# VectorE's order in a fused attention's heads: gate parts, pair sums, states and output additions interleaved anew

## What was changed

VectorE's instructions are the same and stand in another order. The pair's sums are cut into `sums` (U2, U3) and `more_sums` (c22 and U2 + P5), with the states between them in the query/key pair. The square's addition leaves `gate`. The gate's high part goes ahead of the gate pair's sums, the low part stays behind them. In step 3 the first output addition goes ahead of the square's addition and of the decay. Apart from that, the plain gate products (the first head's and the last one's) go by input blocks over both halves instead of half by half, and in the last group GpSimd's split of the next pair's first weights waits for the first two blocks only.

```diff
--- before.py
+++ after.py
@@ -387,12 +387,14 @@
                 p = 6 * g + i
                 pool.wait_ge(s("s4"), p + 1)
                 if plain_ahead:
-                    pool.wait_ge(s("plain_done"), 2)
+                    pool.wait_ge(s("plain_began"), 2)
                 elif not (isinstance(p, int) and p == 0):
                     pool.wait_ge(s("p7"), p)
                 take_wait(nc, top, p)
                 both(w_h[:, 0:A12], w_l[:, 0:A12], raw[:, 0:A12], "wx_ready", "wx_hi", p)
-                if not plain_ahead and not (isinstance(p, int) and p == 0):
+                if plain_ahead:
+                    pool.wait_ge(s("plain_done"), 2)
+                elif not (isinstance(p, int) and p == 0):
                     pool.wait_ge(s("p4"), p)
                 take_wait(nc, top, p)
                 both(w_h[:, A12:WP], w_l[:, A12:WP], raw[:, A12:WP], "wy_ready", "wy_hi", p)
@@ -625,7 +627,7 @@
             nc.vector.memset(acc[:, :, :], 0.0).then_inc(s("dve_const"), 1)
             dve.wait_ge(s("dve_const"), 4)
 
-            def sums(p, n, u1, to22, sq_free):
+            def sums(p, u1, sq_free):
 
                 dve.wait_ge(s("e1"), p + 1)
                 dve.wait_ge(s("p6"), p + 1)
@@ -635,6 +637,9 @@
                 dve.wait_ge(s("u2"), p + 1)
                 dve.wait_ge(s("p7"), p + 1)
                 nc.vector.tensor_tensor(U3, C21, U2, ALU.add).then_inc(s("u3"), 1)
+
+            def more_sums(p, n, to22):
+
                 dve.wait_ge(s("u3"), p + 1)
                 dve.wait_ge(s("p5"), p + 1)
                 if not (isinstance(n, int) and n == 0):
@@ -671,29 +676,36 @@
                 dve.wait_ge(s("squared"), n)
                 nc.vector.scalar_tensor_tensor(out=TH[jp][:, :], in0=TH[jp][:, :], scalar=1.0, in1=SC,
                                                op0=ALU.add, op1=ALU.mult).then_inc(s("gated"), 1)
+
+            def add_square(n):
+
+                dve.wait_ge(s("squared"), n)
                 if not (isinstance(n, int) and n == 1):
                     dve.wait_ge(s("sq_added"), n - 1)
                 nc.vector.tensor_tensor(sq_sum[:, :], sq_sum[:, :], sq, ALU.add).then_inc(s("sq_added"), 1)
 
-            def gate_parts(n, jp, pairs):
+            def gate_high(n, jp, pairs):
 
                 nwcol = nw_half[:, n - 1:n] if isinstance(n, int) else nw_half[:, bass.ds(n - 1, 1)]
                 dve.wait_ge(s("gated"), n)
                 if jp % 2 == 0 and not (isinstance(pairs, int) and pairs == 0):
                     dve.wait_ge(s("out_done"), 4 * pairs)
                 nc.vector.tensor_scalar(g_h[:, jp % 2, :], TH[jp][:, :], nwcol, None, ALU.mult).then_inc(s("g_hi"), 1)
+
+            def gate_low(n, jp):
+
+                nwcol = nw_half[:, n - 1:n] if isinstance(n, int) else nw_half[:, bass.ds(n - 1, 1)]
                 dve.wait_ge(s("g_hi"), n)
                 nc.vector.scalar_tensor_tensor(out=g_l[:, jp % 2, :], in0=TH[jp][:, :], scalar=nwcol,
                                                in1=g_h[:, jp % 2, :], op0=ALU.mult, op1=ALU.subtract
                                                ).then_inc(s("g_ready"), 1)
 
-            def add_out(pair):
-                if not (isinstance(pair, int) and pair == 0):
+            def add_out(pair, i):
+                if i == 0 and not (isinstance(pair, int) and pair == 0):
                     dve.wait_ge(s("out_added"), 4 * pair)
-                for i in range(4):
-                    dve.wait_ge(s("out_done"), 4 * pair + i + 1)
-                    a = acc[:, 2 * i:2 * i + 2, :].rearrange("p a b -> p (a b)")
-                    nc.vector.tensor_tensor(a, a, UNIT[i % 2], ALU.add).then_inc(s("out_added"), 1)
+                dve.wait_ge(s("out_done"), 4 * pair + i + 1)
+                a = acc[:, 2 * i:2 * i + 2, :].rearrange("p a b -> p (a b)")
+                nc.vector.tensor_tensor(a, a, UNIT[i % 2], ALU.add).then_inc(s("out_added"), 1)
 
             def decay(n, g, j):
                 dve.wait_ge(s("q_ready"), n + 1)
@@ -707,28 +719,39 @@
                 jp = (j - 1) % G4
                 p = qk_pair(g, j, last)
                 start = first and j == 0
-                sums(p, n, U1_QK, kT[:, X2], n - 1)
+                sums(p, U1_QK, n - 1)
                 if not start:
                     states(n, jp)
+                more_sums(p, n, kT[:, X2])
                 last_sums(p, n, U1_QK, qT[:, X1], qT[:, X2], kT[:, X1])
                 if not start:
                     gate(n, jp, 2 * g + (1, 1, 2, 2)[j])
+                if j == 3:
+                    add_out(2 * g, 0)
+                if not start:
+                    add_square(n)
+                if not start and j < 3:
+                    gate_high(n, jp, 2 * g)
                 if j == 1 or (j == 2 and not last):
                     pg = g_pair(g, j)
                     one, two = (TH[1], TH[2]) if j == 1 else (TH[3], TH[0])
-                    sums(pg, n, U1_G, two[:, X2], n)
+                    sums(pg, U1_G, n)
+                    more_sums(pg, n, two[:, X2])
                 if not start and j < 3:
-                    gate_parts(n, jp, 2 * g)
+                    gate_low(n, jp)
                 if j == 1 or (j == 2 and not last):
                     dve.wait_ge(s("g_ready"), n)
                     last_sums(pg, n, U1_G, one[:, X1], one[:, X2], two[:, X1])
                     dve.wait_ge(s("c11"), pg + 1)
                 decay(n, g, j)
                 if j == 3:
-                    add_out(2 * g)
-                    gate_parts(n, jp, 2 * g + 1)
+                    for i in (1, 2, 3):
+                        add_out(2 * g, i)
+                    gate_high(n, jp, 2 * g + 1)
+                    gate_low(n, jp)
                 if j == 0 and not first:
-                    add_out(2 * g - 1)
+                    for i in range(4):
+                        add_out(2 * g - 1, i)
                 dve.wait_ge(s("keys_turned"), n + 1)
                 nc.vector.tensor_scalar(k_nat[:, :, :].rearrange("p c d -> p (c d)"), TU,
                                         cst[:, j % 2, 2 * P:2 * P + 1], None, ALU.mult
@@ -747,8 +770,11 @@
                 step(NG - 1, j, False, True)
             states(H0, G4 - 1)
             gate(H0, G4 - 1, 2 * NG + 1)
-            gate_parts(H0, G4 - 1, None)
-            add_out(2 * NG - 1)
+            add_square(H0)
+            gate_high(H0, G4 - 1, None)
+            gate_low(H0, G4 - 1)
+            for i in range(4):
+                add_out(2 * NG - 1, i)
 
             dve.wait_ge(s("sq_summed"), 1)
             nc.vector.tensor_scalar(ms[:, :], SC[:, 0:NT], 1.0 / (H0 * DH0), EPS, ALU.mult, ALU.add
@@ -803,13 +829,14 @@
 
                 return [(s("out_added"), count - 1), (s("out_added"), count)]
 
-            def plain(a_h, a_l, at, done):
-
-                for half, out in enumerate((C11, C12)):
-                    q = slice(half * BANK, (half + 1) * BANK)
-                    for k in range(KT):
-                        w = slice(at[k], at[k] + P)
+            def plain(a_h, a_l, at):
+
+                for k in range(KT):
+                    for half, out in enumerate((C11, C12)):
+                        q, w = slice(half * BANK, (half + 1) * BANK), slice(at[k], at[k] + P)
                         last = mm3(nc, out, a_h[:, w], a_l[:, w], xh_h[:, k, q], xh_l[:, k, q], k == 0, k == KT - 1)
+                    if k == 1:
+                        last.then_inc(s("plain_began"), 1)
                 last.then_inc(s("plain_done"), 1)
 
             def project_v(t, bank, parts=range(KT)):
@@ -910,7 +937,7 @@
                     pe.wait_ge(s("wy_ready"), p + 2)
                     for wait in after_pair(p + 1):
                         pe.wait_ge(*wait)
-                    plain(w_h, w_l, [A11, A11 + P, A12, A12 + P], 2)
+                    plain(w_h, w_l, [A11, A11 + P, A12, A12 + P])
                 if j == 3:
                     output_pair(2 * g, after_pair(p + 1))
                 score(n, start)
@@ -939,7 +966,7 @@
                 project_v(TO[i], i % 4).then_inc(s("v_made"), 1)
             pe.wait_ge(s("wg0_split"), 1)
             pe.wait_ge(s("v_first"), 7)
-            plain(o_h[:, 0, :], o_l[:, 0, :], [0, P, 2 * P, 3 * P], 1)
+            plain(o_h[:, 0, :], o_l[:, 0, :], [0, P, 2 * P, 3 * P])
             pe.wait_ge(s("t_lo"), 4)
             for j in range(G4):
                 step(0, j, True, False)
```

## The computation

```python
qkv = silu(hidden_states @ qkv_w.T)                    # q, k, v of 32 heads x 128
def step(kv, blk):                                     # one block of rows of one head
    cq, ck, cv = blk
    scores = einsum('bhnd,bhmd->bhnm', cq, ck) * diag_decay
    intra = einsum('bhnm,bhmd->bhnd', scores, cv)
    inter = einsum('bhnd,bhde->bhne', cq * q_decay, kv)
    kv_next = kv * block_decay + einsum('bhnd,bhne->bhde', ck * k_decay, cv)
    return (kv_next, intra + inter)
xf = xf * rsqrt(mean(xf * xf, axis=-1) + EPS)          # xf: all heads' outputs, 4096 wide
gate = sigmoid(hidden_states @ gate_w.T)
x = x + (gate * (norm_w * xf)) @ out_w.T
```

## The kernel as it stood

| | before |
|---|---|
| median of three runs | 1972.66 us |
| profiled execution | 1974.55 us, span 1972.8 us |
| TensorE matmul busy | 1857.7 us (94%) |
| VectorE busy | 1132.6 us (57%) |
| GpSimd busy | 972.2 us (49%) |
| ScalarE busy | 475.8 us (24%) |
| mean granted TensorE clock | 0.966 of full speed |

### One profiled run, no edit

The page is one execution under the profiler, slowest core; times in us unless marked ns, Lnnn a source line. Parts: engine busy times, 40 slices in busy tenths (PEclk is TensorE's granted clock), DMA queues, the critical chain, the costliest instruction groups (busy, mean ns, idle before and its releaser), DMA issues. The chain is left out here.

```text
span 1972.8 us, 27473 instructions
## 1 busy us (share of the span) xinstructions
PE 1857.7 (94%) x10157; PEld 1453.4 (74%) x10157; DVE 1132.6 (57%) x1940; ACT 475.8 (24%) x623; POOL 972.2 (49%) x1147
## 2 busy tenths in 40 slices
PE   6999999999999999999999679998899999988999
PEld 5788888888888888888888558886664444456887
DVE  6674674773856747747737543313667888625601
ACT  4211211211211112112112020002414666643200
POOL 5676655755746646557535245544721221234432
PEclk9999999999999999999999879999976999989999
DMA  2111111111111111111101112201033333011112
GB/s 98 46 55 51 44 40 45 43 49 39 43 40 45 48 40 43 35 45 48 48 14 53 43 45 81 84 24 50 22 65 54 53 58 57 8 33 44 49 48 70
DMA packets 50502, 93.57 MB, mean 47 GB/s; under 512 B 8753, under 2 KB 13489, under 8 KB 50033
## 3 DMA queue, kind: packets, MB, share of 16 engines
q1 hardware_dynamic: 49776, 91.13, 16.9%
q10 hardware_dynamic: 640, 1.31, 0.4%
HBM read 76.15 MB, written 2.10 MB: 40 GB/s over the span
## 5 line engine op out<-in xcount | busy, mean ns | idle before, releaser
L366 POOL TENSOR_TENSOR a_w_l<-a_raw,a_w_h 128x1024 fp32r<-128x1024 f32 x96 | 217.8, 2269 | 8.0
L696 DVE TENSOR_TENSOR x<-x,a_ps 128x1024 f32<-128x1024 f32 x64 | 77.3, 1217 | 183.9 <-PE a_ps L165 183.9
L1546 ACT ACTIVATE a_pr<-a_ps 128x1024 f32<-128x1024 f32 (+1 forms) x192 | 153.2, 811 | 88.4 <-PE a_ps L1753 71.5
L1496 POOL TENSOR_SCALAR_AFFINE_SELECT a_pr<-a_pr 128x256 f32<-128x256 f32 x128 | 52.0, 406 | 215.0 <-ACT a_pr L1546 213.3
L1773 PE MATMUL a_ps<-a_K,a_Q 64*128 64x512 f32 (+2 forms) x384 | 137.0, 455 | 11.2 <-DVE a_mx L1652 8.8
L165 PE MATMUL a_ps<-a_tt_h,a_w_l 128*128 128x512 f32 x376 | 147.0, 391 | 0.0
L163 PE MATMUL a_ps<-a_tt_h,a_w_h 128*128 128x512 f32 x376 | 146.5, 390 | 0.0
L164 PE MATMUL a_ps<-a_tt_l,a_w_h 128*128 128x512 f32 x376 | 146.4, 389 | 0.0
L72 POOL TENSOR_TENSOR tick<-neg_half 128x1 f32<-128x1 f32 x120 | 26.4, 220 | 231.6 <-PE a_ps L165 223.0
L1648 DVE CUSTOM_DVE_ANT_0 a_masked<-a_ps,a_mask 128x384 bf16<-128x384 f32 (+3 forms) x256 | 115.1, 486 | 34.1 <-PE a_ps L1773 32.7
L163 PE MATMUL a_ps<-xh_h,a_w_h 128*128 128x512 f32 x290 | 120.0, 414 | 12.1 <-DVE a_th L648 8.4
(11 more groups left out here) (246 smaller groups left out, 4786.4 us busy)
## 6 DMA issues: line engine op xcount, KB each, us to landing
a_raw<-in_a_wpair SPq DMA_DIRECT2D x96, 256.0 KB, 2.6
f_raw<-in_f_w SPq DMA_DIRECT2D x33, 320.0 KB, 2.9
a_raw_s<-in_a_wout SPq DMA_DIRECT2D x32, 256.0 KB, 2.9
f_raw<-in_f_w SPq DMA_DIRECT2D x32, 256.0 KB, 2.6
a_raw_s<-in_a_wv SPq DMA_DIRECT2D x28, 256.0 KB, 2.6
a_cst<-in_a_cst SPq DMA_DIRECT2D x32, 129.0 KB
a_Q<-a_q_h SPq DMA_DIRECT2D x64, 64.0 KB
a_K<-a_k_h SPq DMA_DIRECT2D x54, 64.0 KB
```

Of the source, the lines that this page charges most:

```text
L366: nc.gpsimd.tensor_tensor(to_l, src, to_h, ALU.subtract).then_inc(s(done), 1)
L696: nc.vector.tensor_tensor(a, a, UNIT[i % 2], ALU.add).then_inc(s("out_added"), 1)
L1496: nc.gpsimd.affine_select(tri, tri, [[0, 2], [1, P]], ALU.is_ge, 0.0, base=0, channel_multiplier=-1).then_inc(s("selected"), 1)
L1546: nc.scalar.activation(pr[n % SLOTS][:, 2 * i:2 * i + 2, 0:width], S[at % 2][:, :, skip:skip + width], ACT.Exp, scale=0.25).then_inc(s("sc ...
```

## Measured

Change in run time: -1.2%.

The changed kernel takes 1950.43 us (median of four runs, 1949.02 to 1953.18); the kernel before, with one more run beside it, took 1973.82 us (median of four). The ratio is 0.9877, 95% interval 0.9861 to 0.9894.

The account below looks back on a forecast made before the run. TensorE, busy nearly throughout, was taken to bound the first attention, so only its waits could be won. 13 us (c11) + 7 us (output units) = 20 us off 1972.66, some given back: 1953.5 us, range 1948 to 1963.

Parts of the forecast that it names:

- The wait for c11: First attention: fifteen times a query/key pair's first product waits for the preceding gate pair's c11 addition; 0.87 us each, 13 us.
- How c11 came earlier: VectorE, gate pair: high part stays 2.54 us, first sum about 1.8 us late, c11 still about 1.2 us earlier.
- The prediction's other branch: VectorE, gate pair: if the high part runs faster than 2.54 us ahead of the sums, c11 comes earlier still.
- the 1.8 us of slack: TensorE's products p3 and p4, two and three products later, have about the 1.8 us by which the first sum is late.
- The output units: First attention: eight times an output pair's third unit waits for the first one's addition; moving that wins about 7 of 7.4 us.
- The second addition: Output pair: VectorE's second output addition, now behind the square's and the decay's operations, just comes in time for the fourth unit.
- The states ahead of the pair's last two sums: Query/key pair: the states' new place makes c11 later by under 1 us, which falls into slack.
- The last gate by input blocks: Last gate: counted as nothing, because GpSimd began that split right behind its own weight sums, not behind the gate.
- The strongest way to the other side: High part slowed beside GpSimd, late u2 holds p3 over 1.5 us in fifteen gate pairs, fourth output unit waits: about 1977 us.
- some given back: Whole kernel: part of the 20 us sum is lost again, leaving 1953.5 us from 1972.66; no place named.

## Review

### Why the prediction was right

It forecast 1953.5 us (1948 to 1963), about 19 us less than before, from two of TensorE's waits for VectorE. The measured time is 1950.43 us, and the two waits are the cause: with the gate's high part put back alone the kernel took 1962.01 us, with the first output addition put back alone 1960.54 us, with both put back 1972.96 us, which is 1.001 of the kernel before (0.9997 to 1.0023). With everything else of the change undone instead it took 1947.04 us. The six middle groups (the loop), where the granted clock was 1.00 in every execution, show it most cleanly: 809.76 us before and 793.24 after, 803.41 with the high part put back, 799.52 with the addition put back, 809.95 with both, and the same 793.24 with everything else undone.

- **The wait for c11, forecast at 13 us: about 12.** Fifteen times the first product of the next query/key pair waited until VectorE had freed its bank with the gate pair's c11 addition. The prediction priced it by the distance between starts of TensorE's instructions, 2.57 us with the wait against 1.70 without, and not by the recorded wait of 0.62. Putting the high part back cost 10.17 us for the loop's twelve steps, 0.85 each. The three steps outside the loop lost less than 0.87: the first products of successive query/key pairs stood 27.35 and 27.22 us apart in the first group and stand 26.74 and 26.78 apart after, 0.61 and 0.44 us less; the last group's one such step is 0.7 us shorter.
- **How c11 came earlier: the amount was right, the way partly.** The prediction kept the high part at its 2.54 us, made the gate pair's first sum late by 1.8 us and let c11 come 1.2 us sooner. In the trace the high part takes 1.23 us in its new place, the first sum is late by only 0.38 us (4.85 us behind the gate pair's first matmul, 4.47 before), and the low part, which stays behind the sums, swells from 1.88 to 3.40 us. Both parts together take 4.63 us where they took 4.42. The prediction's other branch, that c11 comes earlier still if the high part runs faster in its new place, so fails: what the high part saved, the low part lost again. What c11 gained, 1.05 us against the scores, is the idle time that the high part filled: 0.69 + 0.68 us before, 0.32 after. Of these 1.05 us 0.87 were needed to lift the wait. Whether TensorE's products p3 and p4 have the 1.8 us of slack that were claimed for them was not put to the test.
- **The output units, forecast at 7 us: about 9.** The third unit of an output pair waited for VectorE's addition of the first, which stood behind the square's addition and the decay. This term was undersized, because it was taken from the recorded waits (7.4 us in all). The starts in step 3 of one group show more: 953.33 to 954.52 us before, 1.19 against the steady 0.23, so 0.96 where the record says 0.80. Putting the addition back cost 6.28 us in the loop's six groups (1.05 each, of which 0.09 stay unexplained) and 2.44 us in the first group; in the last group the same distance shrank by 0.41.
- **The second addition "just comes in time" for the fourth unit.** It does: it ends 0.23 us before that unit's first matmul.
- **The states ahead of the pair's last two sums, forecast to cost nothing.** c11 of the query/key pair starts 5.47 us behind TensorE's first state update of that step, where it was 4.70, so 0.77 us later, and TensorE waits for nothing there.
- **The last gate by input blocks, forecast at 0.** TensorE's wait for the split of the next weights is 2.9 us after and 3.0 before. The reason given holds too: the split started within 0.1 us of the end of GpSimd's own weight sum in both.
- **The strongest way to the other side, 1977 us.** It needed the high part, slowed beside GpSimd, to hold back u2 by over 1.5 us. The high part took 1.23 us there and not 2.54, and the slowing fell on the low part, for which TensorE has no wait on record in the loop.
- **What the sum doesn't hold.** The first attention is 21.3 us shorter by the trace, the profiled span 23.6 us. The second attention, whose instructions are the same, took 3.4 us less and the other stages together 1.1 us more. Over the six profiled executions of the changed kernel, the kernel before and the four experiments the second attention took between 402.8 and 410.2 us, with the granted clock beginning to fall sooner or later. That the timed medians' 23.4 us hold some of the same is likely, but was not shown run by run.
- **What was luck.** The c11 term was 1 us too large and the output term 2 us too small, so the misses partly cancel in the sum, 20 us against the 21 that the two waits gave. The deduction to 19 ("some given back") rested on no row, and no run shows any of it given back.

### What to carry to other kernels

Where one engine is nearly always busy, list its few waits, and price each by the distance between starts with and without the wait: the recorded idle time was 0.62 for a loss of 0.87 us and 0.80 for one of 0.96. Then look in the releasing engine's stream for work that stands ahead of the awaited operation and could fill an idle moment earlier, or could stand behind it; no operation has to become faster. Undo each moved piece alone: here two moves carried the loop's whole gain, 10.2 and 6.3 us, and the states' new place carried nothing. Compare a stretch that ran at the same granted clock in every execution; single totals here held up to 7 us of scatter from other stages.

### What the runs showed of the hardware

The gate's two parts, one splitting operation of VectorE for the high bits and one for the rest, changed their durations with their place and hardly their sum (4.42 us before, 4.63 after). The traces put this down to GpSimd, which holds one of them up in either order. GpSimd's subtraction in the weights' split, in its timeline before:

```profile
927.62 2.39 POOL L366 TENSOR_TENSOR a_w_l<-a_raw,a_w_h 128x1024 fp32r<-128x1024 f32 x1
```

And after:

```profile
910.21 2.39 POOL L366 TENSOR_TENSOR a_w_l<-a_raw,a_w_h 128x1024 fp32r<-128x1024 f32 x1
```

Before, the high part started at 928.02, inside that subtraction, and ended at 930.56, 0.55 us behind its end (930.01); after, the low part started at 910.27 and ended at 913.67, 1.07 us behind the subtraction's end (912.60). The subtraction took 2.39 us both times. In step 3, where GpSimd ran nothing from 935.31 to 949.04 us of the changed kernel's span, the two parts took 0.75 and 1.28 us:

```profile
941.90 0.75 DVE L693 TENSOR_SCALAR a_g_h<-a_th,a_nw_half 128x1024 fp32r<-128x1024 f32 x1
942.68 1.28 DVE L699 SCALAR_TENSOR_TENSOR a_g_l<-a_th,a_nw_half,a_g_h 128x1024 fp32r<-128x1024 f32 x1
```

So each of them ended behind the subtraction by its time alone less 0.2 us, as if nearly all of its work had begun only then. Even the 1.23 us of the high part in its new place include such a wait: it started at 906.19, inside an addition of GpSimd that ended at 906.87, and ended 0.55 us behind it.

The Trainium skill, page "SBUF — State Buffer", section "Who interferes with whom", says that VectorE and GpSimd share one pair of SBUF ports as an exclusive lock, that the one that issues first has it for its whole instruction, and that an operation of VectorE with two SBUF inputs, as the low part is, contends with an operation of GpSimd that reads SBUF. For the high part, a `tensor_scalar` with one such input, the same section says that this form can enter a mode that uses both ports and then contends too. The traces agree in time: the operation that starts second ends shortly after the subtraction, and the first is not slowed (2.39 us each time). Which port was taken, they don't show. So a reordering on VectorE also chooses which of its operations stands behind GpSimd's, and the row of that operation shows the wait as busy time.
